# The output part of a token half inside the attention's last turn, the other half's beside the last layer, and one of two weighting products on GpSimd

### What is the reference?

```python
x = L0_attn(...)   # delta rule in chunks, short and long FIR, a gate over four sources
x = L0_ffn(...)    # attention and a mixture of 8 experts
x = L1_attn(...)   # 16 heads, 8 values each; a second softmax weighs the 8 values
x = L1_ffn(...)    # w1 (silu) * w2, h1 (gelu), h2 (gelu), w3; weights -1, 0, 1
```

```python
score = softmax(q @ k)                       # per head, 256 keys
out = score @ v                              # 8 values of 8 channels per head
comp = softmax([qv, out] @ Ws.T + bs, axis=3)
out = (comp * out).sum(axis=3)               # the weighting product and its sum
out = res + out @ Wf.T + bf
on = layernorm(out)
out = out + relu(on @ Wr1.T + br1) @ Wr2.T + br2
```

### What does the change do?

- **Delta-rule stage.** The window transposes and their copies come first on TensorE and ScalarE (ahead of ScalarE's two square roots), then FIR chunks 0 and 1 on banks 6 and 7, emptied by VectorE; the rest of the preparation uses six banks. Behind each half's `low`, ScalarE copies the four diagonal strips of 32 partitions into `BLOCKS`, and VectorE transposes all of it with one instruction; the result goes with one instruction into `TURNED`, and ScalarE copies it in four strips into `TBD`, after `fir` 6 and after `ws` 0. The short FIR stands ahead of `invert(0)`. The square of `STK` moves from `w` 0 to `ws` 0.
- **Weighting.** VectorE's weigh 1 is gone. GpSimd makes it once `end` is done and counts `c_weighed`; sum 1 waits for that. GpSimd also adds Wf's bias, in two halves, once ScalarE has laid `XL`.
- **Output part.** The second attention, the output part and the last layer are one block. In the turn of element 7, `during_last(i)` puts in `cols` and `ot` 0 (step 0), `br` (1), `wf` 0 (2 on TensorE, 3 on VectorE), the root and application of norm 0 (ScalarE 4, 5), and `nt` 0 (6 on TensorE, 7 on ScalarE). After the turn come `hid` and `ffn` of half 0 beside the finishing of element 7, norms 1 and 2, `xt` 0 and 1, and the last layer's group 0. In it stand, for half 1, `wf` behind `w2`(0,0), `nt` behind `h1`(0,0), `hid` and `ffn` behind `h1`(0,1); norms 4 and 5 behind `h2`(0,1), and `xt` 2 and 3 behind `w3`. `HR` has a second buffer. The norm numbers are new: 0, 1, 2 belong to half 0, and 3, 4, 5 to half 1. Each engine's order is written out by hand.

```diff
+            EARLY = 2
+            for w in range(2):
+                events += [(("win", w, j), "A", next_bank()) for j in range(4)]
+            events += [(("fir", e), "V", [8 - EARLY + e]) for e in range(EARLY)]
+            next_bank = lambda: [next(ring) % (8 - EARLY)]
...
-                        pe.wait_ge(a2_tbd, 4 * x + 4)
+                        pe.wait_ge(a2_spread, 4 * x + 4)
...
+                            if (q, h) == (1, NH - 1):
+                                F.wait_taken(act, key)
+                                if x:
+                                    act.wait_ge(a2_in, x)
+                                for c in range(4):
+                                    own = slice(SUB * c, SUB * c + SUB)
+                                    copy(BLOCKS[own, :, :], GR[x][own, :, own]).then_inc(a2_read, 1)
...
+                        if key in (("fir", 6), ("ws", 0)):
+                            x = int(key[0] == "ws")
+                            act.wait_ge(a2_tbd, x + 1)
+                            for c in range(4):
+                                own = slice(SUB * c, SUB * c + SUB)
+                                copy(TBD[own, :, own], TURNED[own, :, :]).then_inc(a2_spread, 1)
...
-                        for c in range(4):
-                            own = slice(SUB * c, SUB * c + SUB)
-                            nc.vector.transpose(S[own, :, :], GR[x][own, :, own].rearrange("p u j -> p j u"))\
-                                .then_inc(a2_read, 1)
-                        dve.wait_ge(a2_read, 4 * x + 4)
+                            dve.wait_ge(a2_tbd, x)
+                        nc.vector.transpose(S, BLOCKS[:, :, :].rearrange("p u j -> p j u")).then_inc(a2_in, 1)
...
-                        for c in range(4):
-                            own = slice(SUB * c, SUB * c + SUB)
-                            nc.vector.transpose(TBD[own, :, own].rearrange("p u i -> p i u"),
-                                                S[own, :, :].rearrange("p j i -> p i j")).then_inc(a2_tbd, 1)
+                        nc.vector.transpose(TURNED.rearrange("p u i -> p i u"), S.rearrange("p j i -> p i j"))\
+                            .then_inc(a2_tbd, 1)
...
+                    for x in range(2):
+                        nc.gpsimd.tensor_tensor(halves(XL, x), halves(XL, x), rows(pc("bf"), 8), ALU.add)\
+                            .then_inc(e_shift, 1)
+
+                    def weigh(b):
+                        pool.wait_ge(c_own, b * 9 + 8)
...
+                        nc.gpsimd.tensor_tensor(
+                            UP[:, half, :, :], ub[:, half, 0:64].rearrange("p a (r d) -> p a d r", r=R2),
+                            CM[:, half, :].unsqueeze(2).to_broadcast([P, H2, HD2, R2]),
+                            ALU.mult).then_inc(c_weighed, 1)
...
+                    for b in range(B - 1):
+                        weigh(b)
+                    second_bias(0)
+                    weigh(B - 1)
+                    second_bias(1)
...
+                    def during_last(i):
+                        if i == 0:
+                            fill(("cols", 0))
+                            fill(("ot", 0))
+                        elif i == 1:
+                            fill(("br", 0))
+                        elif i == 2:
+                            fill(("wf", 0))
+                        elif i == 6:
+                            fill(("nt", 0))
...
+                    def during_last(i):
+                        if i == 1:
+                            take(("ot", 0))
+                        elif i == 4:
+                            take_root(0)
+                        elif i == 5:
+                            apply(0)
+                        elif i == 7:
+                            take(("nt", 0))
...
+                    finish_step(("weigh", 0), B - 1)
+                    take(("ffn", 0, 0))
+                    take(("ffn", 0, 1))
+                    ask_root(1)
+                    finish_step(("weigh", 1), B - 1)
+                    finish_norm(1)
+                    normed(1)
+                    V.link(add_norm(halves, 0))
+                    ask_root(2)
+                    finish_step(("sum", 0), B - 1)
+                    finish_norm(2)
+                    finish_step(("sum", 1), B - 1)
+                    take(("xt", 0))
+                    take(("xt", 1))
+                    take_all("w2", 0, 0)
+                    take(("wf", 1))
+                    ask_root(3)
+                    take_all("w2", 0, 1)
+                    finish_norm(3)
+                    take_all("h1", 0, 0)
+                    take_all("h1", 0, 1)
+                    take(("ffn", 1, 0))
+                    take(("ffn", 1, 1))
+                    ask_root(4)
+                    take_all("h2", 0, 0)
+                    take_all("h2", 0, 1)
+                    finish_norm(4)
+                    normed(4)
+                    V.link(add_norm(halves, 1))
+                    ask_root(5)
+                    finish_norm(5)
+                    take(("w3", 0, 0))
+                    take(("w3", 0, 1))
+                    take(("xt", 2))
+                    take(("xt", 3))
+                    take_all("w2", 1, 0)
```

More of the change, by code:

```diff
@@ L763, in _ @@
                     copy = lambda dst, src: nc.scalar.activation(dst, src, ACT.Copy)
+                    for w in range(2):
+                        for j in range(4):
+                            take(act, copy, ("win", w, j), a2_act)
                     a_sqrt(NT * NH)
@@ L2199, in _ @@
                         spread(sp, b)
+                    for n in range(4):
+                        sp.wait_ge(e_final, n + 1)
+                        sp.dma_start(quarter(out_dram, n), quarter(X, n)).then_inc(e_stored, 16)
+                    sp.wait_ge(e_stored, 64)
                 @block.gpsimd
@@ L2489, in _ @@
                                                         start=True, stop=True)
+                        elif kind == "cols":
+                            for n, name in enumerate(("g2", "b2")):
+                                last = nc.tensor.matmul(bank[:, n:n + 1], pc(name), ident[:, 0:1], start=True, stop=True)
                         elif kind == "br":
+                            F.wait_taken(pe, ("cols", 0))
                             for c in range(2):
@@ L2545, in _, with scores @@
+                    UM.open_full(pe)
+                    keep_busy(UM.bank(0), pc("wq"), 3)
+                    every_batch(scores, project_next, nothing, turn_max, weighted, nothing, nothing, during_last)
+                    for key in EARLY_KEYS[5:] + LATE_KEYS:
+                        fill(key)
                 @block.scalar
                 def _(act):
+                    def scores(i, b, a):
+                        if b is None:
+                            return
+                        for k in (2 * i, 2 * i + 1):
+                            n = at_m[("exp", k)]
+                            if k >= 4:
+                                UM.wait_full(act, b, at_m[("out", (k - 4) // 2)])
+                            else:
+                                UM.wait_full(act, b, at_m[("out", (k + 12) // 2)], back=1)
+                            UM.wait_full(act, b, n)
+                            nc.scalar.activation(PT[:, k % 4, :, :], PS[:, UM.bank(n), :].rearrange("p (c q) -> p c q", c=2),
+                                                 ACT.Exp).then_inc(c_act, 1)
@@ new lines, in _ @@
+                    UM.open(act, "A")
+                    every_batch(scores, project_next, nothing, nothing, weighted, nothing, finish_early, during_last)
+                    take(("hid", 0, 0, 0))
+                    take(("hid", 0, 0, 1))
+                    finish_early(("end", 0), B - 1)
+                    take(("hid", 0, 1, 0))
+                    take(("hid", 0, 1, 1))
+                    for n in (1, 2):
+                        take_root(n)
+                        apply(n)
+                    take(("xt", 0))
@@ new lines, in _ @@
+                    take(("xt", 1))
+                    take(("ot", 1))
+                    take_all("w1", 0, 0)
+                    take_all("w1", 0, 1)
+                    take_root(3)
+                    for n in range(4):
+                        high_gated(0, 1, n)
+                    apply(3)
+                    take_all("h1", 0, 0)
+                    take(("nt", 1))
+                    take_all("h1", 0, 1)
+                    for n in range(2):
+                        for c in range(2):
+                            take(("hid", 1, n, c))
@@ L2617, in _ @@
+                    for n in range(4):
+                        high_gated(1, 1, n)
+                    for kind, s_ in (("h1", 0), ("h1", 1), ("h2", 0), ("h2", 1)):
+                        take_all(kind, 1, s_)
                     for n in (8, 9):
```

587 lines of the change are left out of this document (290 added, 297 removed).

### Where does the old version spend its time?

The page is one execution under the profiler, slowest core; times in us unless marked ns, Lnnn a source line. Parts: engine busy times, 40 slices in busy tenths (PEclk is TensorE's granted clock), DMA queues, the critical chain, the costliest instruction groups (busy, mean ns, idle before and its releaser), DMA issues. The chain is left out here.

```text
span 956.6 us, 14446 instructions
## 1 busy us (share of the span) xinstructions
PE 701.7 (73%) x5339; PEld 574.5 (60%) x5339; DVE 583.4 (61%) x1332; ACT 441.9 (46%) x907; POOL 85.3 (9%) x98
## 2 busy tenths in 40 slices
PE   3993886998863379550896066999999955659996
PEld 2442786998433248450785043888888844438775
DVE  4118999986286346431332955599998765664474
ACT  3332624543452555320353554555555523467584
POOL 0003202200000100106143002000000001000000
PEclk9997757778885579855698557999999986879998
DMA  5200090000600100002111023111111000000000
GB/s 165 45 0 0 2 152 2 1 1 4 256 1 0 67 1 2 0 3 77 37 32 58 12 88 125 46 45 46 47 55 35 1 1 0 1 1 0 1 23 23
DMA packets 36675, 34.85 MB, mean 36 GB/s; under 512 B 18448, under 2 KB 34704, under 8 KB 35840
## 3 DMA queue, kind: packets, MB, share of 16 engines
q1 hardware_dynamic: 35360, 31.38, 11.1%
q0 software_dynamic: 1248, 2.57, 0.8%
HBM read 20.32 MB, written 5.23 MB: 27 GB/s over the span
## 5 line engine op out<-in xcount | busy, mean ns | idle before, releaser
L2271 PE MATMUL PS<-VXF,PT 128*128 128x128 f32 x1024 | 129.8, 280 | 2.1 <-ACT PT L2293 2.1
L2271 PEld LDWEIGHTS PS<-VXF,PT 128*128 128x128 f32 x1024 | 119.5, 192 | 9.6 <-ACT PT L2293 2.9
L2379 DVE TENSOR_REDUCE MX<-PS 128x2 f32<-128x512 f32 x128 | 81.8, 687 | 30.5 <-PE PS L2236 30.3
L2293 ACT ACTIVATE PT<-PS 128x512 f32<-128x512 f32 x128 | 68.6, 596 | 19.5 <-PE PS L2241 19.4
L2308 ACT ACTIVATE UB<-PS 128x292 f32<-128x292 f32 x64 | 26.5, 415 | 60.2 <-PE PS L2271 60.2
L404 PE MATMUL PS<-XT,WT 128*128 x96 | 42.3, 595 | 1.0 <-ACT XT L290 1.0
L2233 PE MATMUL PS<-SPLIT 32*128 32x256 f32 x256 | 39.3, 325 | 3.1 <-DVE MX L2379 3.1
L1908 ACT ACTIVATE HT<-PS,PB 128x128 f32<-128x128 f32 x92 | 26.3, 368 | 24.4 <-PE PS L1866 18.7
L2606 ACT ACTIVATE PB<-PS,PB 128x512 f32<-128x512 f32 x48 | 33.0, 698 | 7.7 <-PE PS L2521 7.7
L2723 DVE TENSOR_TENSOR HBL<-PB,HBH 128x512 fp32r<-128x512 f32 x32 | 22.1, 690 | 22.6 <-ACT PB L2606 17.5
L2236 PE MATMUL PS<-SPLIT 32*128 32x256 f32 x256 | 32.4, 334 | 3.6 <-DVE MX L2379 2.4
(11 more groups left out here) (471 smaller groups left out, 1759.2 us busy)
## 6 DMA issues: line engine op xcount, KB each, us to landing
SPLIT<-SPLIT SPq DMA_DIRECT2D x64, 128.0 KB, 2.1
PB<-in_pb SPq DMA_DIRECT2D x1, 5016.0 KB, 17.9
PB<-in_pd SPq DMA_DIRECT2D x1, 2888.0 KB, 10.1
X<-in_x SPq DMA_DIRECT2D x2, 1024.0 KB, 4.8
X<-fir_rows SPq DMA_DIRECT2D x2, 1024.0 KB, 6.6
TR<-fir_rows SPq DMA_DIRECT2D x2, 1024.0 KB, 8.6
PA<-in_pa SPq DMA_DIRECT2D x1, 1731.0 KB, 8.5
PC<-in_pc SPq DMA_DIRECT2D x1, 1560.0 KB, 6.4
```

Of the source, the lines that this page charges most:

```text
L2271: last = nc.tensor.matmul(PS[:, UM.bank(n), col:col + P], PT[:, k % 4, c, f * P:(f + 1) * P], v, start=(c == 0), stop=(c == 1))
L2293: nc.scalar.activation(PT[:, k % 4, :, :], PS[:, UM.bank(n), :].rearrange("p (c q) -> p c q", c=2), ACT.Exp).then_inc(c_act, 1)
L2379: nc.vector.tensor_reduce(MX[:, :, k], PS[:, UP_.bank(n), :].rearrange("p (f q) -> p f q", f=2), AX.X, ALU.max, negate=True).then_inc(p_dv ...
```

### How fast was the old version?

| What | Value |
|---|---|
| Median of 3 runs | 965.95 us (960.08 to 970.67) |
| The profiled execution | 958.38 us, span 956.6 us, mean granted clock 0.815 |
| TensorE busy | 701.7 us, 73% |
| VectorE busy | 583.4 us, 61% |
| ScalarE busy | 441.9 us, 46% |
| GpSimd busy | 85.3 us, 9% |

### What was predicted before the run?

Bounds differ by stage: VectorE in delta-rule, TensorE in attention and last layer, a chain of small steps in the output part. -7.5 + 0 + 2.5 - 35.9 + 8 + 9 = -23.9 us; 942.1 us against the median, range 930 to 954.

### What happened to the run time?

Change in run time: -3.4%.

The changed kernel took 933.5 us (median of 4 runs, 929.2 to 940.6) against 968.2 us for the kernel before in the same set (4 runs, 960.1 to 970.7): ratio 0.966, 95% interval 0.957 to 0.976. A second set of six runs gave 934.1 against 962.4 us, ratio 0.972 (0.967 to 0.977). The forecast was 942.1 us, the range 930 to 954, the ratio 0.975. Direction, range and size hold; the gain was larger by some 5 us in the profiled execution, whose span is 927.5 us against 956.6: 29.1 us less, where the sum said 23.9.

The account below looks back on a forecast made before the run.

Parts of the forecast that it names:

- Part 1: Delta-rule stage: single transposes and reordered work end the first half's inverse products 7.5 us earlier (bounds 4 to 11).
- Part 2: Attention turns: GpSimd's product changes nothing, 0 (bounds 0 and 2.4 us); its bias addition ahead of them costs 2.5 us.
- Plus 2.5: Before the first attention turn: GpSimd's bias additions hold VectorE's casts of the maxima, 2.5 us later (bounds 0 and 3).
- Part 3: Second attention's last turn: added TensorE and ScalarE work moves the last exit 5.7 us later (bounds 4 and 9).
- Part 4: Last attention exit to last layer: 65.6 us become 24.0; last layer starts 35.9 earlier, the last turn's 5.7 included.
- Part 5: Last layer takes in the second half: plus 8 us in the first hidden stretch, plus 9 before the second.
- E + 15.6: Last layer: the second half's w1 starts 15.6 us after E, the end of h2; before, 7.1 us after.
- E + 27.0: Last layer: the second stretch of hidden products starts 27.0 us after h2's end, against 17.9 before: plus 9.
- A: Rival, last layer: the second half's 8.3 us run at half clock, 8 more, 950 us; A or B alone 0.14.
- B: Rival: delta-rule gain fails and last-turn stalls reach their bound, 7.5 + 3.3 more, 952.9 us; with A as well 0.08.
- C: Rival, attention turns: GpSimd's product of 7.5 us or more makes every turn wait, kernel slower; chance 0.04.
- D: Rival, last layer: it interleaves better than the forecast's order of waits, 8 us less, 934 us; chance 0.12.

Follow-up runs that it names:

- weigh_dve: The changed kernel with the second weighting product moved back from GpSimd to VectorE; 941.1 us, ratio 0.980 (0.972 to 0.989) to the kernel before.
- norm4_early: The changed kernel with half 1's hidden layer and output after six of eight h1 chunks and norm 4 ahead of h2; 933.6 us (926.8 to 933.8).
- weigh_twice: The changed kernel with GpSimd's weighting product made twice in a row; executed once, 940.8 us, the kernel before beside it 957.7 us.
- after: The changed kernel itself, the whole change against the kernel before; 933.5 us against 968.2, ratio 0.966.

### Why was the prediction right, and where it was not?

**Part 1, the delta-rule stage.** The mechanism and the order of waits were right, the size was about 1 us too good: 6.4 to 6.8 us from the stage's start to the end of the products, 7.5 forecast. The inverse was ready at 140.6 (139.6 forecast; 142.1 to 142.8 in the traces where the whole stage starts about 2 us later). Both transposes shrank as said (1.95 and 1.97 us, has 7.98 and 9.10 for four), and the substitution between them grew from 26.6 to 27.7 us. Products ended at 155.6 (154.8), by other parts than in the forecast: it had the first two of the eight groups of products at full speed and 3.1 us of waiting for ScalarE behind them; they ran at about half the clock (3.78 us) and the wait was 1.23. The trace's -12.1 looked like a better mechanism; 6.6 of it are this gain and 5.5 are column (2), which is the clock. The error of the sum came from taking one execution's clock as the program's: the same stage of the kernel before differs by 8 us between two traces. The prediction's bounds (4 to 11) held it, its range did not name this cause.

**The next stage, +2.1.** No term for it. Its first products ran longer (6.25 us against 5.22 for the first eight, 5.38 against 3.68 for the third eight), more of them at the half clock. These two groups alone are 2.7 us. Of the other traces eight have 338.8 to 340.4 us for the stretch to the first maxima, two have 343.

**Part 2.** Zero in the turns: shown, by column (4) of weigh_dve and by the held product. That GpSimd's product (2.86 us) lies between the plain addition (2.35) and the bound (3.9) was a fair reading; its ratio to VectorE's 2.04 is 1.4, where the Trainium skill (GPSIMD Engine Reference, section 4) has about 2. On the holding the trace agrees with section 1 of that page where it names instructions with two SBUF inputs: VectorE's product was held. Copies and casts out of SBUF were held too; whether they run in the two-port mode that the section also names, no run here shows. Maxima out of PSUM and statistics out of SBUF were not held. Plus 2.5 for the casts: 3.0 in this trace, 1 to 3 over all.

**Part 3.** +5.3 against +5.7 (6.8 to 7.0 in the four traces whose last turn has 4 us at half the clock), and the TensorE wait of 1.38 is the one foreseen (1.2). The terms that the prediction names, 4.9 and 1.2 less 0.7, add up to 5.4 and not to 5.7. The table loads stand directly ahead of their activations (763.49 + 1.28, then 764.78). The drain of 1.38 us per switch that the Trainium skill (ScalarE: Activation LUTs, section "What ACT_TABLE_LOAD costs") adds is not in the trace, and with it the sum would have been off by 3.2 instead of 0.4.

**Part 4.** 22.7 against 24.0 us. The order of links was as walked: VectorE's product, two additions (end 783.0), norm 1, addition (789.2), norm 2 (794.8), transposes. Of the 1.3 us 0.8 are the transposes (3.4 us to the first product instead of 4.2), 0.5 the links ahead of them.

**Part 5.** +7.7 against +8, +8.5 against +9; E + 15.5 for w1 against E + 15.6. norm4_early shows the cause as the prediction put it: without norm 4 in it the gap is 5.4 us shorter. From ScalarE's table at E + 16.5 to the hidden products at E + 27.0 the prediction has 10.5 us and shows no working, where before the same step took 7.0; measured are E + 26.2, with the second w1 partly at half the clock (granted 0.81). That the result is near is in part luck.

**The rivals.** A (half clock for the second half's 8.3 us) didn't come: these pieces took 0.87, 3.43 and 3.57 us, 7.9 in all, with a granted clock of 1.00 from 825 to 842 us. B did not come: of the delta-rule gain about 1 us is missing, and the last turn's stalls are not at their bound. C did not come, since GpSimd's product took 2.86 us and not 7.5; weigh_twice shows for the turns that 7.3 us in two instructions do not make them wait, so the rival's condition would have to be on one instruction. D did not come.

**The median.** 942.1 was the profiled time of before plus its 7.6 us to the median. Now the profiled execution of after is 4 us below its own median. Of the 8.6 us by which 942.1 is too high, 5.2 come from the sum and 3.4 from here.

### What carries over to other kernels?

Read a forecast step by step against a second execution before a surplus is credited to a mechanism: here traces of one stage's program differ by up to 10 us, more than the term being judged. Where TensorE is busy nearly throughout, multiply the length of the stretch by its granted clock before comparing: 69.9 and 83.7 us became 58.7 and 58.6. When an output part is moved beside a following stage, look for the longest chain of small steps that it leaves at the seam (norm, addition, norm) and start its first link as soon as its data is there, even at the price of two table loads on an engine with idle time. Work on GpSimd costs VectorE the rest of the one instruction that is running, so place it where VectorE reads PSUM, and keep single instructions short.

### What did the runs show of the hardware?

- TensorE was granted 0.50 in a window in which it was busy 10.00 of 10 us and had been busy in the windows ahead, and 1.00 in the same window of another execution of the same program. The busy share of these windows does not tell the two apart.
- GpSimd and VectorE hold each other in both directions. In the last turn of after, where both products started within 0.05 us (757.20 and 757.25), VectorE's took its 2.07 us and GpSimd's 4.70 instead of 2.85:

```profile
...
757.20 2.07 DVE L2674 TENSOR_TENSOR UP<-UB,CM 128x1024 f32<-128x1024 f32 x1
...
757.25 4.70 POOL L2303 TENSOR_TENSOR UP<-UB,CM 128x1024 f32<-128x1024 f32 x1 [20.68 <-DVE CM L2668]
```

- The substitution's small VectorE operations took twice as long beside GpSimd's triangle masks (160.8 to 163.8 in after): operations on 184 and 168 elements took 0.66 to 0.73 us, in an undisturbed stretch 0.35 and 0.33.
